# A fifth adjacency buffer in the tail, start-up requests respaced, and TensorE's aggregation moved ahead of its hops

## The edit

ScalarE's start: the request for the gate bias goes to SyncE, with its semaphore `const_in`; of the first four chunks ScalarE requests its half of the first ahead of its first activation, and the other three between the activations that follow. TensorE waits for four instead of five of the first requests. In each step TensorE does `aggregate(step - 1)` ahead of the hops instead of behind them. In the tail a fifth chunk buffer is used, laid over the four `sq` buffers, which are free once the last gate is aggregated. The rows `f_t` and `f_o` of the column blocks lay there: `f_t` moves to `degp` and `rows_sb`, and `f_o` is now the same memory as `f_t`, so that `scale_z` waits for the store of the column block two before it, where `norm3` had waited for that.

```diff
+EXTRA = 1
...
     def add_chunk(self, block, col):
         n = len(self.chunks)
-        buf = n % NAT
+        past = n - self.first_late
+        buf = n % NAT if past < NAT else past if past < NAT + EXTRA else self.chunks[n - NAT - EXTRA].buf
...
-        sq = [sb(f"sq{n}", [P, CW]) for n in range(SQR)]
+        sq_all = sb("sq_all", [P, SQR, CW])
+        sq = [sq_all[:, n, :] for n in range(SQR)]
+        nat.append(sq_all[:, :, :].rearrange("p a (c w) -> p (a c) w", w=CW // A))
...
-        f_res, f_t, f_o = ([t[:, :] for t in three] for three in (m_sb, sq[0:2], sq[2:4]))
+        f_res, f_t = ([t[:, :] for t in two] for two in (m_sb, (degp, rows_sb)))
+        f_o = f_t
...
+        def load_extra(eng, parts):
+            eng.wait_ge(agg_done, GATES)
+            load_chunk(eng, plan.first_late + NAT, parts)
...
# SyncE
             load_x(0)
             load_chunk(sp, 0, (0, 1))
+            sp.dma_start(gb_col[:, :], gate_bias.rearrange("(a b) -> a b", b=1).to_broadcast([P, 1])
+                         ).then_inc(const_in, DMA)
...
             for step in range(STEPS):
+                if step == GATES:
+                    load_extra(sp, (0, 1))
...
# ScalarE
             def scale_z(c):
                 act.wait_ge(z_ps, c + 1)
-                act.wait_ge(agg_done, GATES)
-                act.wait_ge(o_rd, max(0, c - 1))
+                act.wait_ge(deg_ps, NC)
+                act.wait_ge(x1_rd, 2 * NC)
+                act.wait_ge(out_done[c % 2], A * DMA * (c // 2))
...
             def norm3(c):
                 act.wait_ge(inv3, c + 1)
-                act.wait_ge(out_done[c % 2], A * DMA * (c // 2))
                 normalise(f_o[c % 2], f_t[c % 2]).then_inc(o_rd, 1)
...
-            act.dma_start(gb_col[:, :], gate_bias.rearrange("(a b) -> a b", b=1).to_broadcast([P, 1])
-                          ).then_inc(first_in, DMA)
-            for n in range(NAT):
-                load_chunk(act, n, (2, 3))
+            load_chunk(act, 0, (2, 3))
             act.wait_ge(made, 5)
             act.wait_ge(wt_ps, 1)
...
             m_columns(0)
             q_hi(0)
+            load_chunk(act, 1, (2, 3))
             k_hi(0)
+            load_chunk(act, 2, (2, 3))
             square(0)
+            load_chunk(act, 3, (2, 3))
+            act.wait_ge(const_in, 8 * DMA)
...
                     evacuate(c, 1)
                     if c == NC - 1:
+                        load_extra(act, (2, 3))
...
# TensorE
             pe.wait_ge(made, 5)
-            pe.wait_ge(first_in, 5 * DMA)
+            pe.wait_ge(first_in, 4 * DMA)
...
-            pe.wait_ge(const_in, 7 * DMA)
+            pe.wait_ge(const_in, 8 * DMA)
...
+                if 0 < step <= GATES:
+                    aggregate(step - 1)
                 for t in plan.hops_of[step]:
                     hop(t, step)
-                if 0 < step <= GATES:
-                    aggregate(step - 1)
...
# VectorE
             def last_rows():
                 t = f_t[1]
-                dve.wait_ge(o_rd, NC - 2)
+                dve.wait_ge(out_done[1], A * DMA * (NC // 2 - 1))
```

More of the change, by code:

```diff
@@ L87, in __init__ @@
         self.kept = []
+        self.first_late = GATES
         for rg in range(NC):
@@ L90, in __init__ @@
         self.tail = len(self.hops_of)
+        self.first_late = len(self.chunks)
         self.add_tail()
@@ L237, in build @@
         first_in, yl_kept, yl_in, sd_rd, rs_rd, o_late = sems("first_in", "yl_kept", "yl_in", "sd_rd", "rs_rd", "o_late")
-        nat_in = sems(*(f"nat_in{n}" for n in range(NAT)))
+        nat_in = sems(*(f"nat_in{n}" for n in range(NAT + EXTRA)))
         k_in, m_in, q_in = sems("k_in0", "k_in1"), sems("m_in0", "m_in1"), sems("q_in0", "q_in1")
@@ L718, in last_norm @@
                 act.wait_ge(inv3, NC)
-                act.wait_ge(out_done[1], A * DMA * (NC // 2 - 1))
                 normalise(f_o[1], f_t[1], HALVES[0]).then_inc(o_rd, 1)
@@ L1108, in last_rows @@
                 dve.wait_ge(inv3, NC)
-                dve.wait_ge(out_done[1], A * DMA * (NC // 2 - 1))
                 for k in HALVES[1]:
```

## The program it belongs to

```python
# layer 0 (adj is also the recency prior, so the mask is adj * adj)
messages = x @ W_msg + b_msg
q, k     = messages @ W_q, messages @ W_k
gates    = sigmoid(q @ k.T / sqrt(128) + gate_bias) * adj * adj
agg      = gates @ messages
h        = relu(concat([x, agg], 1) @ W_upd + b_upd)
x        = layernorm(x + layernorm(h) * ln_gamma + ln_beta)
# layer 1
a_hat = adj + eye
dinv  = rsqrt(sum(a_hat, -1))
x     = layernorm(x + relu((a_hat * dinv[:, None] * dinv[None, :]) @ x @ W + b))
```

## Baseline

| what | value |
|---|---|
| median of 3 runs | 2638.58 us (2636.71 to 2640.69) |
| profiled execution, its own time | 2642.46 us |
| span of its profile | 2640.6 us |
| TensorE matmul (PE) busy | 2542.8 us, 96% |
| GpSimd (POOL) busy | 1961.6 us, 74% |
| VectorE (DVE) busy | 1728.7 us, 65% |
| ScalarE (ACT) busy | 1416.5 us, 54% |
| mean granted TensorE clock | 0.988 of full |
| DMA | 588.82 MB, mean 223 GB/s |

### Profiler output for the unedited kernel

One profiled execution on the slowest core, in us unless ns is written; L12 is line 12 of the kernel. 1 busy time (PEld: TensorE's weight loads), 2 busy tenths in 40 slices (PEclk: granted clock), 3 DMA queues, 4 the chain that ended last, 5 costly groups with the idle time before them and its releaser, 6 DMA issues.

```text
span 2640.6 us, 26275 instructions
## 1 busy us (share of the span) xinstructions
PE 2542.8 (96%) x8362; PEld 1530.4 (58%) x8362; DVE 1728.7 (65%) x1903; ACT 1416.5 (54%) x1611; POOL 1961.6 (74%) x1649
## 2 busy tenths in 40 slices
PE   5999999999999999999999999999999999999997
PEld 3555655565566566655666566665656565666443
DVE  3776776577657766676657666575566565665776
ACT  3666675466556655575456644465444466444123
POOL 3777698669887888698877878778778688886132
PEclk9999999989999999999999999999999999999999
DMA  9999998979979998797789889897897987788997
GB/s 239 263 263 266 239 243 240 208 173 237 254 183 230 229 267 189 206 249 221 219 220 219 204 208 248 218 221 187 211 240 188 237 194 188 201 210 195 257 287 168
DMA packets 495025, 588.82 MB, mean 223 GB/s; under 512 B 18340, under 2 KB 453544, under 8 KB 494888
## 3 DMA queue, kind: packets, MB, share of 16 engines
q10 hardware_dynamic: 243040, 315.59, 46.6%
q1 hardware_dynamic: 251848, 271.55, 42.0%
HBM read 548.80 MB, written 38.27 MB: 222 GB/s over the span
## 4 chain that ended last, share of the span: by engine, by line
PE 58%; POOL 14%; issue 4%; DMA 1%; DVE 1%; SPq 1%; ACT 1%; DVEq 0%; POOLq 0%; ACTq 0%
PE acc L866 17%; PE hop_ps L896 16%; PE lg L847 13%; PE hop_ps L903 10%; POOL degp L469 6%; POOL degp L471 5%; DMA nat<-in_adj 1%; POOL adj_lo L475 1%; DVE stats L1048 0%; PE hop_ps L915 0%; PE hop_ps L926 0%; PE hop_ps L925 0%; DVEq L1049 0%; POOL rs L517 0%; POOL sd L515 0%
## 5 line engine op out<-in xcount | busy, mean ns | idle before, releaser
L1012 DVE TENSOR_TENSOR sq<-lg,sq 128x1024 f32<-128x1024 f32 x512 | 624.5, 1220 | 785.4 <-ACT lg L648 785.0
L847 PE MATMUL lg<-q_sb,k_sb 128*128 128x512 f32 x3072 | 993.1, 458 | 16.0 <-DVE sq L1012 15.2
L1005 DVE STREAM_TRANSPOSE adjT<-nat 128x1024 f32<-128x1024 f32 x800 | 960.0, 1223 | 40.0 <-DMA nat<-in_adj 35.8
L866 PE MATMUL acc<-sq,m_sb 128*128 128x512 f32 x2048 | 971.8, 597 | 0.0
L648 ACT ACTIVATE lg<-lg,small 128x1024 f32<-128x1024 f32 x512 | 555.2, 1084 | 694.3 <-PE lg L847 679.0
L847 PEld LDWEIGHTS lg<-q_sb,k_sb 128*128 128x128 f32 x3072 | 578.7, 189 | 359.6 <-issue 228.8
L469 POOL TENSOR_TENSOR degp<-degp,adjT 128x512 f32<-128x512 f32 x496 | 637.5, 1285 | 55.6 <-DVE adjT L1005 13.6
L475 POOL TENSOR_TENSOR adj_lo<-adjT,adj_hi 128x1024 fp32r<-128x1024 f32 x210 | 498.0, 2378 | 227.7 <-ACT adj_hi L655 227.4
L471 POOL TENSOR_TENSOR degp<-degp,adjT 128x512 f32<-128x512 f32 x496 | 636.6, 1283 | 38.9
L866 PEld LDWEIGHTS acc<-sq,m_sb 128*128 128x128 f32 x2048 | 388.8, 191 | 345.8 <-issue 311.0
L644 ACT ACTIVATE sq<-adjT 128x1024 f32<-128x1024 f32 x512 | 537.8, 1050 | 93.5 <-DVE adjT L1005 81.7
(11 more groups left out here) (101 smaller groups left out, 750.9 us busy)
## 6 DMA issues: line engine op xcount, KB each, us to landing
nat<-in_adj SPq DMA_DIRECT2D x400, 512.0 KB, 7.4
nat<-in_adj ACTq DMA_DIRECT2D x400, 512.0 KB, 10.0
k_sb<-k_split ACTq DMA_DIRECT2D x56, 1024.0 KB, 9.9
m_sb<-messages ACTq DMA_DIRECT2D x56, 512.0 KB, 11.4
y_s<-y_split SPq DMA_DIRECT2D x21, 512.0 KB, 11.9
k_split<-k_sb SPq DMA_DIRECT2D x8, 1024.0 KB, 8.5
q_split<-sT SPq DMA_DIRECT2D x14, 512.0 KB, 10.3
q_sb<-q_split ACTq DMA_DIRECT2D x14, 512.0 KB, 11.3
```

Of the source, the lines that this page charges most:

```text
L847: last = nc.tensor.matmul(lg[g % 2][:, bank(slot)], k_sb[j % 2][:, kp, tile_at(2 * t.v + slot)], q_sb[:, qp, bank(h)], start=(kp == 0 and ...
L866: last = nc.tensor.matmul(acc[:, bank(h)], m_sb[j % 2][:, tile_at(2 * t.v + slot)], sq[g % SQR][:, bank(slot)], start=(at in (0, V) and sl ...
L1005: nc.vector.transpose(adjT[t.n % RING][:, :].rearrange("p (k c s) -> p k c s", k=2, s=BLK), nat[ch.buf][:, :, 2 * t.v * BLK:(2 * t.v + 2) ...
L1012: nc.vector.tensor_tensor(sq[g % SQR][:, :], lg[g % 2][:, :], sq[g % SQR][:, :], ALU.mult).then_inc(gated, 1)
```

## Expected

The prediction took TensorE, busy for 96% of the span, to bound the kernel. Start, order and tail summed as 2638.6 - 10 - 1 - 3 = about 2625 us, range 2614 to 2635.

## On the chip

New time over old: 0.9945, so faster.

| what | before | after |
|---|---|---|
| median | 2639.64 us, 4 runs (2636.71 to 2640.78) | 2622.83 us, 4 runs (2619.22 to 2624.77) |
| ratio after / before | | 0.9945, 95% interval 0.9929 to 0.9962 |
| profiled execution, its own time | 2642.46 us | 2622.86 us |
| TensorE waits for adj_lo, whole span | 19.6 us in 11 waits | 9.3 us in 6 waits |
| TensorE waits for the gate product, whole span | 15.2 us | 24.6 us |

Between the medians the kernel is 16.8 us faster. The measured ratio is not the quotient of the two medians; by it the gain is 0.55%, 14.5 us. The forecast was 2625 us. The sum held; two of its three terms did not.

The account below looks back on a forecast made before the run.

Parts of the forecast that it names:

- The order is neutral, 1 us: In each step, aggregate ahead of the hops leaves GpSimd's time from hop to hop unchanged; 1 us gained.
- The start gives 10 us, and keeps it: At the start, message columns begin about 9.9 us sooner, the chain behind keeps its length, and the gain lasts: 10 us.
- The tail gives 3 us: In the tail, a fifth buffer starts one chunk earlier, rows stored where scaled give some back: 3 us gained.
- The way to the other side: In the tail, scale_z's store wait costs four blocks 4.9 us each, fifth buffer gives nothing: 2648 us; slower by over 0.2%: 0.06.

## Looking back

### Why the sum held and two of its terms did not

The change gained 16.8 us between the medians and 0.55%, 14.5 us, by the ratio (0.9945, 0.9929 to 0.9962). 14 us were forecast. **The main cause is the order of TensorE's work within a step**: with the aggregate ahead, the hops stand 1.7 us later behind the step's logits, and the hops that wait for GpSimd's low part wait 9.3 instead of 19.6 us. With the old order put back in the changed kernel the ratio was 0.9978, so the order is worth about 0.33%, 8.7 us; alone in the old kernel it gave 0.9971, 7.6 us: over half of the 0.55%. The waits for the low part shrank by 10.3 us, which is enough for it. (By medians the same two comparisons give 11.6 and 4.9 us.) With the aggregate ahead only in steps whose hops need a low part, the whole gain was there (0.9943, waits 9.1 us); ahead only in the other steps, the waits stayed at 18.0 us and the ratio was 0.9970.

- **"The order is neutral, 1 us": wrong, and this is the step that failed.** The prediction argued that the hop which frees GpSimd's buffers moves back by the same aggregate, so that GpSimd has as long from hop to hop as before. That would hold for work that waits for the buffer. But none of the eleven low parts that hops waited for shows idle time of GpSimd ahead of it. Near 650 us ScalarE's high part was ready at 647.16, and GpSimd, in its own row sums, began the low part at 652.17; it ended 4.4 us behind the start of the step's logits in both kernels. The hop moved against that, and nine of the eleven waits shrank: five are gone, three are 1.7 us shorter, one aggregate, such as the one near 650 us (2.54 to 0.81 us) and the longest (4.92 to 3.20 us), and one is 0.3 us shorter. In two the prediction was right: they follow another such hop by 10.06 and 12.32 us, that distance did not change (10.07 and 12.33), and the waits stayed (0.48 and 2.73 us before, 0.49 and 2.79 after). Over the 10 us that hold the wait of 2.54 us the granted clock had been 0.70; with 0.81 us it was 1.00. So near 650 us clock was gained too; over the whole span it was not (0.988 before, 0.987 after). The traces say the same. The lead, by which an instruction starts sooner than in the profile before, grew between TensorE's first transposes for layer 1 and the first `z_rows` by 11.7 to 18.1 us in five kernels with the aggregate ahead of the hops that wait, and by 4.6 and 7.6 us in the two with it behind them: some 8 us between the means. Why those two grew at all is not shown; the profile before is of an execution slower than the median, so a single pair of traces overstates the order.
- **"The start gives 10 us, and keeps it": first half right, second wrong.** The chain up to the first logits was read well: the message columns came 10.3 us sooner for 9.9 forecast. But the prediction followed TensorE only to there and said that the chain behind kept its length. ScalarE's six other requests had not gone away; all stood ahead of its first sigmoid, the last two took 8.75 us, and the lead fell from 11.7 us at the first logits to 2.5 us at the next. At the first transposes for layer 1 it was 4.0 us, and 1.8 to 3.0 us in four other kernels with this start. With the requests for chunks 2 and 3 moved behind the sigmoids of steps 1 and 3, TensorE's wait of 10.47 us became 1.61, the lead at those transposes was 10.5 us, and the kernel took 2614.04 us, ratio 0.9914 (0.9890 to 0.9938). The 10 us were there to be had. The start was not run by itself, and its share in the run times is open: the changed kernel with the old tail, that is with the new start and order, had 0.9972 (0.9953 to 0.9990), no less than the order alone with 0.9971. The Trainium skill, "DMA: Bandwidth & Descriptors", section "Issuing engines are not separate DMA queues", calls the time an engine spends on initiating a transfer "usually small relative to the DMA itself"; at this start the measurement differs: two requests took 8.75 us, where requests of that kind land in 10.2 us at the median.
- **"The tail gives 3 us": right in direction, a little small.** With the tail put back the ratio was 0.9972 (0.9953 to 0.9990), which overlaps that of the changed kernel (0.27%, 7 us, between the two); in the traces the lead grew from the first to the last `z_rows` by 4.0 to 7.3 us in five kernels with the fifth buffer, and by -1.2 and 2.8 us in two without. Roughly 4 to 7 us.
- **The way to the other side happened once instead of four times.** The prediction feared that `scale_z`, now held by the store two blocks before, would cost four blocks 4.9 us each. One `scale_z` waited 4.6 us for that store. The price was right and showed on the chain:

```profile
2557.30 10.40 issue
2567.74 2.35 POOL degp L563
...
2573.74 1.14 DVE adjT L1021
2574.92 3.46 PE hop_ps L912 x4
```

In this chain of waits of the changed kernel (start us, us, what), GpSimd's bias comes 10.40 us behind its last inverse, where the other blocks show 5.3 to 5.6; VectorE's statistics and turns stand behind it, and TensorE waited 5.27 us for that tile. In the lead it is a dip from 19.4 us at the fifth `z_rows` to 16.1 at the sixth, and 19.2 at the seventh.

So 10 + 1 + 3 = 14 forecast became roughly 2 to 4 for the start (from traces), 7 to 9 for the order (from ratios) and 4 to 7 for the tail (from both): 13 to 20, for 14.5 to 16.8 measured. That the sum came so close is luck: an error of -6 to -8 us in the start met one of +6 to +8 us in the order.

### What to carry to other kernels

When an engine waits for a helper, ask what the helper was doing just before: if it was busy with its own queue of work rather than waiting for your buffer, putting ready work of your own ahead of the wait can buy up to its full length, and only the steps with the wait need it (at two waits here, close behind another, it bought nothing). When a request is taken off a start-up chain, follow every engine one activation further than the first gain, because a request that is only moved still holds the engine that issues it. Read a reordering's worth from ratios over several runs, not from two traces.

### What was not expected of the hardware

- Two requests of 512 KB each took 8.75 us of ScalarE's program at 25.63 us and left it idle for 7.79 us of them, while the pair at 2.65 us took 1.56 and the pair at 19.42 us took 0.86 us.
- A wait of 2.54 us of TensorE in an otherwise full stretch was followed by the lower clock: 0.70 over the 10 us in which it fell, against 1.00 around the same hop with a wait of 0.81 us. A wait of 2.79 us at another place of the changed kernel was not: 1.00 over the 10 us that hold it and the next 10.
